# Attention turned and projected in halves, spread stacking transfers, and router logits taken between the turns of raw tokens

### What does this kernel compute?

```python
x = L0_attn_x                                  # (4, 512, 128)
xn = _layernorm(x)
x = x + attn(xn) + ffn(xn)

# attn: 16 heads of 8
latent = (xn @ Wk + xn @ Wv) @ W_down_kv       # 32 wide
q, k, v = xn @ Wq, latent @ W_up_k, latent @ W_up_v
scores = (q k^T) * scale * exp(-0.0001 * |i - j|)
attn = softmax(scores) v, heads joined, @ Wo

# ffn: 8 experts, the two best of each token
logits = xn @ Wr.T + br
topk_vals, topk_idx = top_k(logits, 2);  w = softmax(topk_vals)
out = sum_e cw_e * (gelu(xn @ W1[e].T + b1[e]) @ W2[e].T + b2[e])
ffn = layernorm(out + xn) * ln_w + ln_b
```

### Which lines change?

At the start, PE takes the logits of a batch as soon as its raw tokens are turned and copied. The three unread products between the batches' logits go, the ten behind them become three, and the four behind `turn_tokens(1)` go. The latent and up products move behind the router and behind the logits. ACT's copies follow that order: the copies of the up product stand behind the first four scaled tiles, `keep_rows(0)` behind `keep_turned(3)`, and the copy of the values of batch 0 moves from ACT to DVE. POOL clears the values' padding first and the big stacking buffer after the centring.

The core of the diff:

```diff
-        PROJECT_ROUNDS = (4, 5, 6)
-        PROJECT_AT = [TURN_AFTER + 2 * GROUP * (2 * round + 1) + 4 for round in PROJECT_ROUNDS]
+        TURN_PARTS = {41: (0, 0), 44: (0, 1), 73: (1, 0), 76: (1, 1), 111: (2, 0), 114: (2, 1)}
+        PROJECT_PARTS = {89: (0, 0), 92: (0, 1), 105: (1, 0), 108: (1, 1), 121: (2, 0), 124: (2, 1)}
+        AFTER_TURNED, AFTER_ADDED = {2: 2, 4: 4, 6: 6}, {5: 2, 6: 4}
-        MULTIPLY_AT = [n + 2 for n in PROJECT_AT]
-        IDLE = (10, 10, 4)
+        IDLE = (10, 3, 4)
...
-            nc.gpsimd.memset(stacked_words[:, 0, :], 0.0).then_inc(rows_clear, 1)
-            pool.wait_ge(chain_in, 16)
-            nc.gpsimd.tensor_scalar(centre, ident, -1.0 / D, None, ALU.add).then_inc(centre_ready, 1)
             nc.gpsimd.memset(v_sb[:, :, :, HD:VW], 1.0).then_inc(v_ones, 1)
             nc.gpsimd.memset(v_sb[:, :, :, VW:2 * VW], 0.0).then_inc(v_ones, 1)
             nc.gpsimd.memset(minus_half, -0.5).then_inc(xb_step, 1)
+            pool.wait_ge(chain_in, 16)
+            nc.gpsimd.tensor_scalar(centre, ident, -1.0 / D, None, ALU.add).then_inc(centre_ready, 1)
+            nc.gpsimd.memset(stacked_words[:, 0, :], 0.0).then_inc(rows_clear, 1)
...
+                        unit_of = (b - 1) * UNITS // B
+                        for kind in (RIGHT, KEYS, LEFT):
+                            for product in in_order(kind):
+                                sp.wait_ge(fast_scores, unit_of)
+                                stack_row(b, kind, product)
+                                unit_of += 1
...
+            pe.wait_ge(router_ready, 1)
+            route(0)
             turn_raw(2)
+            route(1)
+            turn_raw(3)
+            route(2)
+            route(3)
             pe.wait_ge(prep_copied, 1)
             pe.wait_ge(wup_in, 16)
             nc.tensor.matmul(ps[:, 7, 0:2 * D], wlatT_sb[:], wup_sb[:], start=True, stop=True).then_inc(prep_psum, 1)
-            turn_raw(3)
-            pe.wait_ge(router_ready, 1)
-            pe.wait_ge(prep_copied, 1)
-            for b in range(B):
-                route(b)
-                if b < B - 1:
-                    idle_products(1)
             idle_products(IDLE[1])
...
-            pe.wait_ge(prep_copied, 2)
             turn_tokens(0)
             idle_products(IDLE[2])
+            pe.wait_ge(prep_copied, 2)
             turn_tokens(1)
-            idle_products(IDLE[2])
...
+                def turn_part(b, half):
+                    if half:
+                        pe.wait_ge(attnT_ready, 2 * b + 1)
+                    elif b == 2:
+                        pe.wait_ge(out_ready, 4)
+                    else:
+                        pe.wait_ge(fast_done, 2 * b + 2)
+                    for t in (2 * half, 2 * half + 1):
+                        last = nc.tensor.transpose(ps[:, TURN_BANK, t * P:(t + 1) * P],
+                                                   attn[:, b * QT + t, :, :].rearrange("p h d -> p (h d)"), ident)
+                    last.then_inc(attnT_psum, 1)
+
+                def project_part(b, half):
+                    pe.wait_ge(attnT_ready, 2 * (b + 1))
+                    if half:
+                        pe.wait_ge(out_ready, 2 * b + 1)
+                    else:
+                        pe.wait_ge(fast_done, b + 5)
+                    for t in (2 * half, 2 * half + 1):
+                        last = nc.tensor.matmul(ps[:, TURN_BANK, t * D:(t + 1) * D], attnT[:, b * QT + t, :], wo_sb,
+                                                start=True, stop=True)
+                    last.then_inc(wo_psum, 1)
...
+                    if n - 1 in TURN_PARTS:
+                        keep_part(*TURN_PARTS[n - 1])
+                    if n - 1 in PROJECT_PARTS:
+                        add_part(*PROJECT_PARTS[n - 1])
```

76 lines of the change are left out of this document (39 added, 37 removed).

### Where does the old version spend its time?

One profiled execution on the slowest core, in us unless ns is written; L12 is line 12 of the kernel. 1 busy time (PEld: TensorE's weight loads), 2 busy tenths in 40 slices (PEclk: granted clock), 3 DMA queues, 4 the chain that ended last, 5 costly groups with the idle time before them and its releaser, 6 DMA issues.

```text
span 245.0 us, 5072 instructions
## 1 busy us (share of the span) xinstructions
PE 227.6 (93%) x1722; PEld 125.0 (51%) x1722; DVE 171.8 (70%) x403; ACT 198.8 (81%) x378; POOL 190.0 (78%) x196
## 2 busy tenths in 40 slices
PE   8999899999999999997899899998989999999973
PEld 3855688999989999993112121121211322322312
DVE  2766848778888867786657667577675876856742
ACT  2568787976757776679999999999999989989951
POOL 9770388898886676996999999999899999999200
PEclk9979999999999999999999999999999999999999
DMA  6997011121245646714960189211881010010011
GB/s 195 443 448 322 13 48 54 54 78 54 80 118 148 182 103 185 181 46 143 248 139 21 35 191 219 61 25 32 214 217 42 0 46 2 0 45 1 4 43 47
DMA packets 18190, 27.73 MB, mean 113 GB/s; under 512 B 3041, under 2 KB 15233, under 8 KB 17905
## 3 DMA queue, kind: packets, MB, share of 16 engines
q1 hardware_dynamic: 15552, 22.47, 30.4%
q0 software_dynamic: 2272, 4.66, 7.8%
q10 hardware_dynamic: 336, 0.25, 0.4%
HBM read 13.27 MB, written 4.65 MB: 73 GB/s over the span
## 4 chain that ended last, share of the span: by engine, by line
PE 50%; ACT 26%; DVE 12%; issue 9%; DMA 1%; DVEq 1%; POOL 0%; ACTq 0%; POOLq 0%
ACT shared L1005 25%; PE ps L708 13%; PE ps L719 12%; PE ps L794 6%; PE ps L593 4%; PE ps L776 4%; DVE ps L1260 3%; PE ps L697 2%; PE ps L753 1%; PE ps L586 1%; DMA shared<-xn_scr,source_i 1%; DVE shared L1106 1%; PE ps L806 1%; DVE shared L1129 1%; PE ps L579 1%
## 5 line engine op out<-in xcount | busy, mean ns | idle before, releaser
L1005 ACT ACTIVATE shared<-ps 128x1024 f32<-128x1024 f32 x128 | 120.1, 1049 | 4.3 <-DVE ps L1260 3.2
L1260 DVE TENSOR_TENSOR ps<-ps,mend_sb 128x256 f32<-128x256 f32 (+1 forms) x128 | 69.6, 562 | 32.8 <-PE ps L776 26.7
L794 PE MATMUL ps<-shared,v_sb 128*18 128x512 f32 x512 | 67.4, 598 | 1.3 <-ACT shared L1005 1.1
L373 POOL DMA_INDIRECT shared<-xn_scr,source_i x39 | 48.6, 1246 | 25.3 <-DVE source_i L1111 11.2
L966 ACT ACTIVATE shared<-ps,shared 128x128 f32<-128x128 f32 x156 | 44.8, 374 | 19.3 <-PE ps L708 16.0
L776 PE MATMUL ps<-stacked 64*128 64x512 bf16 x256 | 48.2, 385 | 8.7 <-ACT shared L1005 4.9
L776 PEld LDWEIGHTS ps<-stacked 64*128 64x128 bf16 x256 | 12.2, 93 | 76.1 <-ACT shared L1005 56.9
L1129 DVE COPY shared<-panels 128x1156 f32 x37 | 33.7, 913 | 11.2 <-issue 4.4
L719 PE MATMUL ps<-shared 128*128 128x128 f32 x312 | 41.6, 276 | 0.0
L708 PE MATMUL ps<-shared 128*128 128x128 f32 x312 | 41.3, 275 | 0.0
L708 PEld LDWEIGHTS ps<-shared 128*128 128x128 f32 x312 | 38.1, 192 | 0.5 <-issue 0.3
(11 more groups left out here) (184 smaller groups left out, 253.9 us busy)
## 6 DMA issues: line engine op xcount, KB each, us to landing
panels<-weights SPq DMA_DIRECT2D x1, 4624.0 KB, 19.2
stacked<-parts SPq DMA_DIRECT2D x36, 128.0 KB
stacked<-early SPq DMA_DIRECT2D x36, 128.0 KB
y_scr<-y_rows SPq DMA_DIRECT2D x19, 128.0 KB
x_sb<-x_tiles SPq DMA_DIRECT2D x4, 256.0 KB, 4.8
xn_scr<-x_sb SPq DMA_DIRECT2D x2, 512.0 KB, 6.5
panels<-x_tiles SPq DMA_DIRECT2D x1, 1024.0 KB
fold_sb<-fold SPq DMA_DIRECT2D x1, 768.0 KB, 7.3
```

The source lines that it names most:

```text
L373: nc.gpsimd.indirect_dma_start(x_rows[:, i % X_SLOTS, :], None, xn_scr, bass.IndirectOffsetOnAxis(ap=source_i[:, i:i + 1], axis=0)).then_i ...
L794: last = nc.tensor.matmul(ps[32 * g:32 * g + 2 * VW, OUT_BANK, :], v_flat[:, at:at + 2 * VW], probs_fast[:, duo % DUO_SLOTS, g // 2, g % 2 ...
L1005: nc.scalar.activation(probs_fast[:, duo % DUO_SLOTS, couple, :, :], ps[:, score_bank(n):score_bank(n) + 2, :], ACT.Exp).then_inc(fast_pro ...
L1260: nc.vector.tensor_tensor(both, both, mend_sb[:, mends].unsqueeze(1).to_broadcast([P, 2, mends.stop - mends.start]), ALU.mult).then_inc(fa ...
```

### What were the times without the change?

| | us |
|---|---|
| median of 3 runs | 248.26 |
| lowest, highest of them | 247.13, 248.32 |
| the profiled execution | 246.91 |
| its span, first to last instruction | 245.0 |
| PE busy in it | 227.6 |
| ACT busy in it | 198.8 |
| DVE busy in it | 171.8 |
| POOL busy in it | 190.0 |

### What happened to the run time?

Change in run time: -1.2%.

| | kernel before | changed kernel |
|---|---|---|
| median of 4 executions, us | 248.18 (247.13 to 248.32) | 244.56 (244.46 to 245.08) |
| profiled execution, us | 246.91 | 244.46 |
| its span, us | 245.0 | 242.4 |
| first exponential, us | 112.04 | 110.53 |
| first to last exponential, us | 123.40 | 122.37 |

The ratio is 0.9881, with a 95% interval of 0.9836 to 0.9925. In a later comparison on another chip, 6 executions of the same changed kernel against 11 of the kernel before gave 0.990 (0.9874 to 0.9926). So the change is faster by about 1.1%: 2.8 to 3.6 us.

A forecast was written before the change was run, and what follows sets the result against it. It saw the start bound by ACT's exponentials, expert products and unread products, with the prefix held on PE, and projections delaying attention. Start 2.4 and attention 0.7 off 248.26 gave 245.2 us; 8 in 10 range 243.0 to 247.3.

The forecast's parts named there:

- The attention term: Attention units: projection gaps of 2.95 us go, twelve halves add 2.2; net gain taken as 0.7 us.
- free behind odd: Attention units: halves behind odd units 41, 73, 89, 105, 111 cost 0, behind 121 0.16 us.
- The start term: Start, up to POOL's first gather: 2.4 us gained, with ends of 1.2 and 2.8.
- the clock falls at 12.8 as before: Start, PE behind the logits: clock low only from about 12.8 to 16.2, so the prefix starts at 16.65.
- the landing: Start, second `xn_scr` transfer: if it lands no earlier than 25.6, gather at 25.9, gain 2.25 for 2.6 us.
- its own input, the reciprocal root, was there at 11.71: Start, DVE: with the root there at 11.71, it takes up the logits at about 11.8, 1.35 us earlier.
- rival A: Start: the lower clock stays past 16.2, projections take twice their 4.4 us, start's gain gone; 247.6 us; chance 0.12.
- the logits' earlier end: Start, PE: last logits end near 11.8 for 13.05, so DVE takes them up 1.35 us earlier.
- B: Attention units: PE's queue hides the halves behind even units too; net gain 2.9, time 243.0 us; chance 0.08.
- C: Attention units: each half costs 0.43, attention loses 2.2, total 248.1 us, no change; chance 0.08.
- D: Start: clock falls before about 10.5, last logits at 14.2, prefix 1.4 us later; 251 us; chance 0.06.
- E: Start: the gather waits for `xn_scr` beyond 25.9; up to 246.4 us; chance 0.66 together with the forecast.

The follow-up runs named there:

- six runs with a star: Follow-up runs whose first gather waited for the second `xn_scr` transfer, which landed last; the gather started 0.69 to 2.45 us after the list's last step.
- e7_pool: The changed kernel with POOL's clears in the old order, the 128x6144 one first: 245.01 us, ratio 0.9902 to the kernel before.
- e8_both: The changed kernel with POOL's clears in the old order and second halves moved to units 45, 77, 93, 109, 125: 243.82 us, ratio 0.9869.
- e2_halves: The kernel before with only the turns and projection products split into halves, start and stacking as before: 247.34 us, ratio 0.9973.
- e9_unread: The kernel before with fewer unread products alone (none between logits, three for ten behind, none behind the second scaled turn): 245.21 us, ratio 0.9908.
- e1_start: The kernel before with the changed kernel's start alone, attention and stacking as before: 245.53 us, ratio 0.9926.
- e5_noidle: The changed kernel without any unread products left between logits and prefix: 245.32 us, ratio 0.9919 to the kernel before.
- e11_two: e8_both with ACT's root ahead of its last raw copy and two unread products for four between scaled turns: 242.87 us, ratio 0.9822.

### Why was the prediction right, and where its steps failed?

**The forecast** of 245.2 stands beside 244.56, inside the range, and the sign was right. The sum for the profiled execution was 243.8; it took 244.46. That the forecast is off by only 0.6 is in part luck: the gain between the profiled executions was put 0.65 too high, and the 1.35 added for the median 1.25 too high, since the changed kernel's median lies only 0.10 above its profiled execution.

**The attention term** (0.7) measured 0.69. Two of its prices were too small, and gains that I had not named made up for them, which is luck in the size. The half turn takes 0.37 on PE where I had 0.30, and the half product 0.65 where I had 0.55: I had halved a group's duration, and the time from start to start is not that. With these numbers the room of 0.07 to 0.08 behind an even unit that I had read from the earlier trace rows is exact: 0.37 - 0.29 = 0.08 and 0.65 - 0.57 = 0.08. The halves behind the units 44, 76, 92 and 108 together cost 0.30 more than I had put (0.29 in place of 0.23 twice, 0.57 in place of 0.48 twice). Against it, the last batch lost 0.62 instead of 0.64 and, with unit 120, gained 0.09 besides; the units 51 and 83 gained 0.11. The odd units 41, 73, 89, 105 and 111 cost nothing, as said. But the lesson "free behind odd" does not carry over: 43, 75 and 113 were not free.

**The start term** (2.4) was too large for the profiled pair, whose first gather gained 1.38, near the low end of 1.2. Three steps failed.
First, "the clock falls at 12.8 as before" and the end at 16.2. It fell at 10.64 and stayed low until 17.46. The up product (1.15 from start to start, against the 0.6 that I had put), three unread ones (1.26), the turns and four more unread ones ran at 1.2 GHz. This is rival A in the small: the low level passed 16.2, which the prediction named as a sign of being wrong, but it ended before the projections. The price was 1.2 us of prefix, 17.89 against 16.65, and since the list follows the prefix as a block (8.38 behind it in both kernels), of the list too.
Second, the landing. I had seen that the second transfer lands at 25.6 and read from it a gather at 25.9, taking 0.30 for the handover. The six runs with a star show about 0.87. So 25.6 stood for 26.45, and with that landing a gain of 1.7 was all that the start could give, whatever PE and DVE did. The term should have been bounded by that; the changed kernel stands 0.1 from this bound (25.8 and 0.87, against 26.77).
Third, "its own input, the reciprocal root, was there at 11.71" was taken as fixed. It moved to 12.64. About half of this is the last load of tokens: DVE's statistics started their last group at 8.24 in place of 7.75. The rest is DVE's small step, 0.57 in place of 0.26, and 0.13 in a later one; in e7_pool and e8_both it is a wait of 0.96 and 1.21 for ACT's root. I had said that POOL's moved clear costs nothing, and had looked only at POOL's own list; and of ACT's copies I had looked at the two behind the root, not at the one ahead of it. In the changed kernel this cost nothing, because the experts were marked at 17.15, 0.74 ahead of the prefix. With the prefix at 16.65 as forecast it would have been the bound.

That the medians moved by 3.6 and not by 2.45 has to do with the profiled execution of before, which was among its shorter ones. The forecast of 245.2 had carried the difference of 1.35 between that execution and the median along as a constant, and that step failed: the difference goes with the length of the low level, 3.4 us in the profiled execution of before and most likely 6.8 in its median one, while the changed kernel had the long one in all its 10 executions. Against e2_halves, the one profile of the old start with the long low level, the changed kernel's first gather came 3.2 us earlier (26.77 against 29.99).

What made the gain is not what I had put first. My sum had the logits' earlier end as its heart (1.35). The changed kernel took them up 0.52 earlier (12.64 against 13.16), and in e9_unread DVE took them up only 0.34 earlier, and the gain was the same. What suffices is plainer: 14 of the 21 unread products no longer stand on PE ahead of the prefix, whose input had been ready for 1.6 us, and then the transfer is next.

**Rivals.** B (halves free) and C (halves dear, 0.43 each) are both refuted by the gaps. D (slower) needed the fall of the clock before 10.5; it came at 10.64, and in e1_start at 10.58, so this was closer than its chance of 0.06 suggests. D's price was for a fall at 9.4: low from 10.64, the logits ended at 12.46, not at 14.2, and the prefix came earlier than before, not later. E, a gather that waits for `xn_scr`, was the rival to watch. It had been read as an accident beyond 25.9. It is the next bound itself: it stands right behind the changed kernel and holds six of the twelve experiments.

**The page on the clock.** The Trainium skill, "TensorE: Matmul & The Clock Gate", Part 4, says that turns don't count as busy for the clock as products do. No run isolates this. The prediction held against it that turns had most of PE's time up to 12 us, which misread the rows: they had 2.4 us of it, the first ten unread products 4.45. The changed kernel held full level from 3.8 to 10.64 with turns in 2.6 us and logits in 2.8 us of that time, which speaks weakly against it; e5_noidle, with only the up product and turns between logits and prefix, stayed low, which speaks for it, but PE was idle there for 22% of the stretch as well. By the rule the time would be rival A's, 247.6; with the low level through the first projections, e5_noidle measured 245.3 against 247.05 beside it.

**What stays open.** What decides whether an execution of the kernel before has the short or the long stretch of low clock. What the new order of the logits is worth by itself. And why the second transfer landed at 25.6 to 26.2 in eleven of the profiled executions and at 26.8 to 27.2 in three. A place ahead of the weights in the queue is what I would try next; it was not run. An earlier issue alone promises little, as the last section shows. Of what was run, the order of e11_two and its places for the halves are the best: 242.87.

### What carries over to other kernels?

Price an insertion at the exact slot, on every engine that works for the next step: room there (0.08 us behind even units here) decides, not the piece's size alone, and the same half can cost nothing at one slot and 0.6 at another. When work is moved on one engine, look at what it is moved past on the others: a moved turn held up its copy, and that held up a root that a third engine needed. And when a gain at the start is forecast, work out the other input of the step at which it ends, with its handover read from a case where it really came last: here that input, a transfer, allowed 1.7 us and no more.
